# Time mix: the reciprocal root of the norm over heads as one power on GpSimd, in place of a root on ScalarE and a reciprocal on VectorE

## The chip, the cores and the metric

The kernel runs on one core of a Trainium2 chip. The metric is the device time of one execution in microseconds (us); lower is better. The core's engines are named as in the profile: PE is TensorE (PEld its weight loads), DVE is VectorE, ACT is ScalarE, POOL is GpSimd, SP is the sync engine, which only issues DMAs here. Each engine works through its own instructions strictly in the order in which they are written; between engines there are only semaphores.

## The reference, cut to what matters

Four blocks run over x of 16 x 256 tokens x 512 features: an attention (A), a wide attention (B), an RWKV block, and an attention with an MLP (E, F). The RWKV block is split in the kernel into time mix (C) and channel mix (D). What the change touches is the norm over each head of 16 features in the time mix:

```python
_, out = jax.lax.scan(step, s0, rkvw)            # s = a + w_t * s ; 256 steps
og = out.reshape(b, l, h, s_)                    # h = 32 heads of s_ = 16
m = og.mean(-1, keepdims=True)
va = ((og - m) ** 2).mean(-1, keepdims=True)
og = ((og - m) / jnp.sqrt(va + 1e-05)).reshape(b, l, e) * gn_w + gn_b
x1 = x + og * g @ Wo.T
```

Everything is float32. For one batch element there are 256 x 32 values of `va + 1e-05`; their reciprocal root is what is computed in another way.

## The kernel before, in words

**Turns and steps.** `time_mix` handles one batch element after another in a software pipeline. A turn `c` (18 of them, `TURNS = range(B + 2)`) works on three batch elements at once: the front (mixing, projections to v, decay, r, g, k) of element c, the scan over time of element c - 1, and the tail (head norm, gate, store) of element c - 2. So the tail runs in turns 2 to 17: sixteen times, fourteen of them beside a full front and a full scan. A turn has 32 half steps `s` on PE, DVE and ACT, and 16 steps on POOL and SP; POOL's step s stands for the half steps 2s and 2s + 1. The order within each engine is written out by hand by these numbers.

**The scan.** The 256 time steps are handled in pairs. An element has 16 units of four value rows each. For a unit, DVE multiplies k and v (`product_kv`, L1260), POOL adds the two steps of a pair (`add_pairs`, L1345), DVE scans over 128 pairs (`unit`, L1271), POOL multiplies the state by r (`multiply`, L1335), PE sums over the state's rows (`reduce`, L997), and DVE evicts every eight units (L1279). In its step s POOL does `multiply` of the unit before and `add_pairs` of the unit ahead, then whatever else the step holds. DVE's scan of unit N waits for `add_pairs` of N and, by its three buffers, for `multiply` of N - 3; it also waits for the decay that ACT writes to a bank every fourth unit (`decay_in`, L1072).

**The front's mixes.** Five times per turn PE makes a product (`up`, L897), DVE mixes (L1187), POOL adds (`add`, L1328) and PE projects (`plain_T`, L885). The fourth mix stands at half step 16 of DVE; its product `up(b, 3)` at half step 15 of PE. The fourth add is in POOL's step 9, the fifth in step 11, and PE's projection to the gate g waits for the fifth.

**The tail.** PE subtracts means (L1013), ACT squares (L1146), PE gives the variance (L1025, half step 12). DVE adds EPS into `s2`, a tile of 128 x 64 (L1291, half step 13). ACT takes the root of `s2` in place (L1149, half step 15); DVE takes its reciprocal (L1294, half step 16). ACT spreads it over the 16 features of each head into `sq_t` (L1152), PE turns that over (L1041, half step 18), DVE multiplies (L1300), ACT applies weight and bias (L1158), POOL multiplies by the gate (L1382, step 12), and SP stores. DVE's eviction of the gate in the same buffer (L1239, half step 25) waits for that multiplication.

**The layer norms.** The reciprocal root of a token's layer norm is made on POOL already, in `norm_rstd`: an add of EPS (L243) and a power with exponent -0.5 (L245), each on a tile of 128 x 2, against the constant tile `mhalf`.

Of the kernel before, what the change touches and what calls it, by code (L numbers as in the profile page):

```python
# [9 lines left out]
ALU = mybir.AluOpType  # L10
ACT = mybir.ActivationFunctionType
AX = mybir.AxisListType

P = 128
B = 16
T = 256
NT = T // P
# [4 lines left out]
RH = 32  # L22
# [51 lines left out]
def program(nc, d):  # L74
    PE, DVE, ACTE, POOL, SP = nc.tensor, nc.vector, nc.scalar, nc.gpsimd, nc.sync
    top = ExitStack()
    sig = Signals(nc, top)
    with top:
# [13 lines left out]
        mhalf = tile(top, "mhalf", [P, NT])  # L92
# [642 lines left out]
        def time_mix(x_in, z_out, weights, wts):  # L735
# [6 lines left out]
            with ctx:  # L742
# [7 lines left out]
                for t_ in (gn_w, gn_b):  # L750
# [20 lines left out]
                th = both(ctx, tile, "C_th", [P, 2, T])  # L771
# [22 lines left out]
                ld_v, st_v = [sig.dma(f"C_ld_v{i}") for i in range(NV)], sig.dma("C_st_v")  # L794
                xposed, w1mm, w2mm, mmp, tdmm, td2mm, cmm, cpmm, red, meaned, var, rbc = [
                    sig(f"C_{n}") for n in ("xposed", "w1mm", "w2mm", "mmp", "tdmm", "td2mm", "cmm", "cpmm", "red", "meaned", "var", "rbc")]
                xa_made, tx, v_made, tdt, w_log, w_put, w_made, r_made, thd, s0_put, sq, std, spreadr, zev = [
                    sig(f"C_{n}") for n in ("xa", "tx", "v", "tdt", "w_log", "w_put", "w", "r", "th", "s0_put", "sq", "std",
                                            "spreadr", "zev")]
                bn, agg, nrm, sxed, xi, mixed, ruk, rk, k_decayed, pv, g_made, cv, kv, scanned, yev, centred, veps, inverse, zn = [  # L800
                    sig(f"C_{n}") for n in ("bn", "agg", "nrm", "sxed", "xi", "mixed", "ruk", "rk", "k_decayed", "pv", "g", "cv", "kv", "scanned", "yev",
# [260 lines left out]
                def act_program():  # L1062
# [78 lines left out]
                    def tail(b, s):  # L1141
                        if s == 6:
                            ACTE.wait_ge(*centred(2 * b + 2))
                            if b:
                                ACTE.wait_ge(*rbc(2 * b))
                            ACTE.activation(sq_t[:, :, :], yT[b % 2][:, :, :], ACT.Square).then_inc(*sq.inc())  # L1146
                        elif s == 15:
                            ACTE.wait_ge(*veps(2 * b + 2))
                            ACTE.activation(s2[:, :], s2[:, :], ACT.Sqrt).then_inc(*std.inc())  # L1149
                        elif s == 16:  # L1150
                            ACTE.wait_ge(*inverse(b + 1))
                            ACTE.activation(sq_t[:, :, :].rearrange("p c t -> p (c t)").rearrange("p (k j h) -> p k j h", j=RS, h=GH),  # L1152
                                            s2[:, :].rearrange("p (k h) -> p k h", h=GH)[:, :, None, :].broadcast_to([P, NT * KC, RS, GH]),
                                            ACT.Copy).then_inc(*spreadr.inc())
                        elif s == 20:
                            ACTE.wait_ge(*zn(2 * b + 2))
                            for m in range(KC):
                                ins = ACTE.activation(zT[:, m, :], zT[:, m, :], ACT.Identity, scale=gn_w[:, m:m + 1], bias=gn_b[:, m:m + 1])  # L1158
                            ins.then_inc(*zev.inc())
# [16 lines left out]
                def dve_program():  # L1176
# [104 lines left out]
                    def tail(b, s):  # L1281
                        if s == 6:
                            for c2 in range(2):
                                DVE.wait_ge(*meaned(2 * b + c2 + 1))
                                DVE.tensor_tensor(chunk2(yT[b % 2], c2), chunk2(yT[b % 2], c2), as2(FB[c2]), ALU.subtract).then_inc(*centred.inc())
                        elif s == 13:
                            if b:
                                DVE.wait_ge(*spreadr(b))
                            for t in range(NT):
                                DVE.wait_ge(*var(2 * b + t + 1))  # L1290
                                DVE.tensor_scalar(s2[:, t * RH:(t + 1) * RH], FA[t][:, 0:RH], EPS, None, ALU.add).then_inc(*veps.inc())  # L1291
                        elif s == 16:
                            DVE.wait_ge(*std(b + 1))
                            DVE.reciprocal(s2[:, :], s2[:, :]).then_inc(*inverse.inc())  # L1294
                        elif s == 19:
                            if b:
                                DVE.wait_ge(*st(b))
                            for c2 in range(2):
                                DVE.wait_ge(*rbc(2 * b + c2 + 1))
                                DVE.tensor_tensor(chunk2(zT, c2), chunk2(yT[b % 2], c2), as2(FB[c2]), ALU.mult).then_inc(*zn.inc())  # L1300
# [24 lines left out]
                def pool_program():  # L1325
                    def add(b, i):
                        POOL.wait_ge(*mixed(10 * b + 2 * i + 2))
                        POOL.tensor_tensor(mf[i % 3][:, :, :], mf[i % 3][:, :, :], xaT[:, :, 1:T + 1], ALU.add).then_inc(*added.inc())  # L1328

                    def multiply(N):  # L1330
                        b, g = N // UN, N % UN // QN
                        POOL.wait_ge(*scanned(N + 1))
                        if N % (UN // 2) == 0:
                            POOL.wait_ge(*r_decayed(2 * b + N % UN // (UN // 2) + 1))
                        POOL.tensor_tensor(Vk[N % NV][:, :, :].rearrange("p j (t e) -> p j t e", e=2),  # L1335
                                           Sx[N % NX][:, :, :, None].broadcast_to([P, JQ, TP, 2]),
                                           rT[b % 2][:, g:g + 1, :].rearrange("p c (t e) -> p c t e", e=2).broadcast_to([P, JQ, TP, 2]),
                                           ALU.mult).then_inc(*multiplied.inc())

                    def add_pairs(N):  # L1340
                        v = Vk[N % NV]
                        POOL.wait_ge(*kv(N + 1))
                        if N >= NX:
                            POOL.wait_ge(*scanned(N - NX + 1))
                        POOL.tensor_tensor(Kp[N % NX][:, :, 1:TP], v[:, :, 0:T - 2:2], v[:, :, 1:T - 2:2], ALU.add).then_inc(*paired.inc())  # L1345

                    def decay_r(b, c2):
                        second = chunk2(rT[b % 2], c2)[:, :, 1:T:2]
                        POOL.wait_ge(*rk(2 * b + c2 + 1))
                        POOL.wait_ge(*w_made(b + 1))  # L1350
                        POOL.tensor_tensor(second, second, chunk2(wT, c2)[:, :, 0:T:2], ALU.mult).then_inc(*r_decayed.inc())

                    def add_pv(b, c2):
                        second = chunk2(cvT[b % 2], c2)[:, :, 1:T:2]
                        POOL.wait_ge(*pv(2 * b + c2 + 1))
                        POOL.tensor_tensor(second, second, pv_t[:, 2 * c2:2 * c2 + 2, :], ALU.add).then_inc(*cvp.inc())

                    ADD_AT = {2: 0, 3: 1, 4: 2, 9: 3, 11: 4}
                    norm_rstd(nst, 0, agg, nrm, rstd)
                    for c in TURNS:  # L1360
                        for s in range(UN):
                            before, ahead = units(c, s, 1), units(c, s, -1)
                            if before is not None:
                                multiply(before)
                            if ahead is not None:
                                add_pairs(ahead)
                            if 1 <= c <= B and s == 1:
                                decay_r(c - 1, 1)
                            if 1 <= c <= B and s == 5:
                                add_pv(c - 1, 1)  # L1370
                            if c < B and s in ADD_AT:
                                add(c, ADD_AT[s])
                            if c < B and s == 8:
                                POOL.wait_ge(*w_log(2 * c + 2))
                                if c >= 2:
                                    POOL.wait_ge(*w_put(KC * (c - 1)))
                                POOL.tensor_tensor(wl2[c % 2][:, :, :], wl[:, :, 0:T:2], wl[:, :, 1:T:2], ALU.add).then_inc(*w_pair.inc())
                            if c + 1 < B and s == 9:
                                norm_rstd(nst, c + 1, agg, nrm, rstd)
                            if c >= 2 and s == 12:  # L1380
                                POOL.wait_ge(*zev(c - 1))
                                POOL.tensor_tensor(zT[:, :, :], zT[:, :, :], gT[c % 2][:, :, :], ALU.mult).then_inc(*z_made.inc())  # L1382
                            if c < B and s == 13:
                                decay_r(c, 0)
                            if c < B and s == 15:
                                add_pv(c, 0)
# [727 lines left out]
```

## Time and profile before

| | |
|---|---|
| median of 3 runs | 4426.78 us (4422.47 to 4427.94) |
| profiled execution | 4419.5 us |
| its span | 4417.8 us |
| mean granted TensorE clock | 0.932 of full |
| busy, share of the span | PE 90%, PEld 72%, DVE 58%, ACT 40%, POOL 57% |
| time mix | about 1100 to 2460 us of the span |

The 1.7 us between the span and the execution's own time lie outside the span and don't change with the kernel's inside. Where a row names a releaser (`<-DVE C_S L1271`), the engine sat idle for the time given until that instruction was done. Tile names have their buffer numbers left out, so `C_s` is both the tile `s2` and the start states `s0`; a row's line tells them apart.

### The profile page before, as it was taken

Reading aid. Unit: us, or ns where it says so; the run is one execution under the profiler, and the core shown is the slowest. Engines: PE = TensorE matmul, PEld = TensorE weight load, DVE = VectorE, ACT = ScalarE, POOL = GpSimd, SP = SyncE. Lnnn points to the kernel's source line nnn. Section 1 sums busy time; section 2 is a strip of 40 time slices with the busy share of each in tenths; the row PEclk is TensorE's granted clock in tenths of the full one; section 3 lists DMA queues with packets and bytes.
Section 4 is the critical chain, followed back from the end, with each engine's and each line's share of the span. In section 5 each row is a group of like instructions: output and inputs, shape, how many; then the busy total and the mean of one; then the engine's idle time right before and its main releaser. Section 6 shows DMA issues by size and latency. Waiting matters only on the chain. (4 is left out here: it accounts for less than half of the span.)

```text
span 4417.8 us, 68982 instructions
## 1 busy us (share of the span) xinstructions
PE 3954.5 (90%) x24992; PEld 3199.5 (72%) x24992; DVE 2566.4 (58%) x5804; ACT 1756.8 (40%) x4451; POOL 2517.9 (57%) x2106
## 2 busy tenths in 40 slices
PE   6999996999789998999987699969999987999999
PEld 5777775898566666666664588757777767999998
DVE  5777664343477778777787466556767753121211
ACT  4666664332122222222222333346666653333332
POOL 3776765111388888888888466537777761111110
PEclk9999998999788898888887799979999988999999
DMA  4555443322345444444444222154444423000000
GB/s 130 126 126 125 122 125 91 123 86 68 74 120 138 113 128 133 122 133 120 126 129 124 91 67 68 48 135 121 121 121 121 121 72 103 27 22 20 30 20 20
DMA packets 312930, 431.54 MB, mean 98 GB/s; under 512 B 69808, under 2 KB 217776, under 8 KB 312592
## 3 DMA queue, kind: packets, MB, share of 16 engines
q1 hardware_dynamic: 305680, 401.96, 34.6%
q0 software_dynamic: 6912, 25.17, 1.4%
q8 instruction: 200, 3.28, 0.3%
q14 instruction: 138, 1.13, 0.1%
HBM read 267.64 MB, written 58.72 MB: 74 GB/s over the span
## 5 line engine op out<-in xcount | busy, mean ns | idle before, releaser
L1335 POOL TENSOR_TENSOR C_V<-C_S,C_rT 128x1024 f32<-128x1024 f32 x256 | 552.1, 2157 | 129.3 <-DVE C_S L1271 128.8
L697 POOL TENSOR_SCALAR A_s<-A_s,A_rsum 128x256 f32<-128x256 f32 x512 | 473.7, 942 | 206.2 <-DVE A_rsum L670 204.2
L697 POOL TENSOR_SCALAR E_s<-E_s,E_rsum 128x256 f32<-128x256 f32 x512 | 473.3, 942 | 188.5 <-DVE E_rsum L670 188.5
L2009 DVE TENSOR_TENSOR F_hp_lo<-F_h,F_hp_hi 128x512 fp32r<-128x512 f32 x128 | 89.6, 700 | 465.3 <-ACT F_hp_hi L1974 465.2
L1271 DVE TENSOR_TENSOR_SCAN C_S<-bank,C_K 128x512 f32<-128x512 f32 x256 | 310.6, 1213 | 45.5 <-POOL C_K L1345 35.2
L491 ACT ACTIVATE E_s<-E_s,E_smin 128x256 f32<-128x256 f32 x512 | 256.1, 502 | 194.5 <-DVE E_smin L584 190.1
L491 ACT ACTIVATE A_s<-A_s,A_smin 128x256 f32<-128x256 f32 x512 | 256.0, 502 | 194.4 <-DVE A_smin L584 188.1
L1260 DVE TENSOR_TENSOR C_V<-C_V,vbank 128x1024 f32<-128x1024 f32 x256 | 307.7, 1202 | 13.9 <-DMA C_V<-act_vT 13.9
L1345 POOL TENSOR_TENSOR C_K<-C_V 128x508 f32<-128x508 f32 x256 | 276.0, 1078 | 54.5 <-DVE C_V L1260 54.4
L997 PE MATMUL bank<-C_V,C_gather 128*32 128x256 f32 x2048 | 188.4, 433 | 74.4 <-DVE C_yT L1279 50.6
L584 DVE CUSTOM_DVE_ANT_0 E_s<-vbank,E_mb 128x256 f32<-128x256 f32 x512 | 194.4, 416 | 53.9 <-PE vbank L374 53.7
L584 DVE CUSTOM_DVE_ANT_0 A_s<-vbank,A_mb 128x256 f32<-128x256 f32 x512 | 194.5, 416 | 43.8 <-PE vbank L374 42.4
L2042 POOL TENSOR_TENSOR F_aTp_lo<-F_aT,F_aTp_hi 128x1024 fp32r<-128x1024 f32 x16 | 38.4, 2398 | 314.9 <-ACT F_aTp_hi L1992 314.9
L117 PE MATMUL bank<-w_pj_hi,F_hp_lo 128*128 128x512 f32 x512 | 202.2, 395 | 0.0
L117 PE MATMUL bank<-w_pj_hi,F_hp_hi 128*128 128x512 f32 x512 | 202.2, 395 | 0.0
L117 PE MATMUL bank<-w_pj_lo,F_hp_hi 128*128 128x512 f32 x512 | 201.8, 394 | 0.0
L385 PE MATMUL bank<-ident,E_s 128*128 128x128 f32 x1024 | 162.9, 283 | 38.5 <-POOL E_s L697 26.4
L385 PE MATMUL bank<-ident,A_s 128*128 128x128 f32 x1024 | 160.3, 280 | 35.4 <-POOL A_s L697 26.8
L1328 POOL TENSOR_TENSOR C_mix<-C_mix,C_xaT 128x1024 f32<-128x1024 f32 x80 | 174.4, 2180 | 24.1 <-DVE C_mix L1187 24.1
L385 PEld LDWEIGHTS bank<-ident,E_s 128*128 128x128 f32 x1024 | 116.8, 143 | 87.4 <-POOL E_s L697 49.8
L385 PEld LDWEIGHTS bank<-ident,A_s 128*128 128x128 f32 x1024 | 116.6, 141 | 84.0 <-POOL A_s L697 56.5
L997 PEld LDWEIGHTS bank<-C_V,C_gather 128*32 128x32 f32 x2048 | 46.5, 113 | 159.7 <-issue 121.9
(402 smaller groups left out, 12407.3 us busy)
## 6 DMA issues: line engine op xcount, KB each, us to landing
C_V<-act_vT SPq DMA_DIRECT2D x256, 512.0 KB
A_Qs<-A_QKp_hi SPq DMA_DIRECT2D x128, 128.0 KB, 2.5
A_Ks<-A_QKp_hi SPq DMA_DIRECT2D x128, 128.0 KB, 2.5
E_Ks<-E_QKp_hi SPq DMA_DIRECT2D x128, 128.0 KB, 2.5
E_Qs<-E_QKp_hi SPq DMA_DIRECT2D x128, 128.0 KB, 2.5
A_raw<-in_ctx SPq DMA_DIRECT2D x16, 512.0 KB, 4.1
A_whole<-in_xT SPq DMA_DIRECT2D x16, 512.0 KB, 5.2
A_Qs<-A_QKp_lo SPq DMA_DIRECT2D x64, 128.0 KB, 2.6
```

The costliest lines, as they stand in the source:

```text
L117: ins = PE.matmul(out, lhs[x], rhs[y], start=first and i == 0 and j == 0, stop=last and i == n - 1 and j == 2)
L385: ins = PE.transpose(tb[:, kt * T + t * P:kt * T + (t + 1) * P], sm[h % NS][:, t, kt * P:(kt + 1) * P], ident[:, :])
L491: ins = ACTE.activation(sm[h % NS][:, t, :], sm[h % NS][:, t, :], ACT.Exp, scale=-1.0, bias=smin_t[:, t, h:h + 1], accum_out=ssum[:, t, h: ...
L584: DVE.tensor_tensor_reduce(out=sm[h % NS][:, t, :], in0=sb[h % 2][:, t * T:(t + 1) * T], in1=mb[b % 2][:, :], scale=1.0, scalar=FMAX, op0= ...
L697: POOL.tensor_scalar(sm[h % NS][:, t, :], sm[h % NS][:, t, :], rsum_t[:, t, h:h + 1], None, ALU.mult).then_inc(*normed.inc())
L997: ins = PE.matmul(YB[32 * j:32 * (j + 1), G % 2 * T:(G % 2 + 1) * T], gather[:, q, :], Vk[N % NV][:, j, :], start=q == 0, stop=q == QN - 1)
L1260: DVE.tensor_tensor(Vk[N % NV][:, :, :], Vk[N % NV][:, :, :], kb[g // 2][:, None, g % 2 * T:(g % 2 + 1) * T].broadcast_to([P, JQ, T]), ALU ...
L1271: DVE.tensor_tensor_scan(Sx[N % NX][:, :, :].rearrange("p j t -> p (j t)"), WB[:, :], Kp[N % NX][:, :, :].rearrange("p j t -> p (j t)"), 0 ...
L1328: POOL.tensor_tensor(mf[i % 3][:, :, :], mf[i % 3][:, :, :], xaT[:, :, 1:T + 1], ALU.add).then_inc(*added.inc())
L1335: POOL.tensor_tensor(Vk[N % NV][:, :, :].rearrange("p j (t e) -> p j t e", e=2), Sx[N % NX][:, :, :, None].broadcast_to([P, JQ, TP, 2]), r ...
L1345: POOL.tensor_tensor(Kp[N % NX][:, :, 1:TP], v[:, :, 0:T - 2:2], v[:, :, 1:T - 2:2], ALU.add).then_inc(*paired.inc())
L2009: DVE.tensor_tensor(hp[n % NH][1][:, :, :], hf[n % 2][:, :, :], hp[n % NH][0][:, :, :].bitcast(F32), ALU.subtract).then_inc(*lo_h.inc())
```

## The change

The root on ACT and the reciprocal on DVE are gone, with the semaphore between them. POOL gets one instruction in its step 7, behind `multiply` and `add_pairs` of that step: `s2` to the power -0.5 in place, by a two-operand instruction over 128 x 64 whose second operand is one column of `mhalf`, broadcast. It waits for the same signal `veps` of DVE, and gives the signal `inverse` for which ACT's spread at half step 16 waits. Nothing else moves.

```diff
-                        elif s == 15:
-                            ACTE.wait_ge(*veps(2 * b + 2))
-                            ACTE.activation(s2[:, :], s2[:, :], ACT.Sqrt).then_inc(*std.inc())
...
-                        elif s == 16:
-                            DVE.wait_ge(*std(b + 1))
-                            DVE.reciprocal(s2[:, :], s2[:, :]).then_inc(*inverse.inc())
...
+                            if c >= 2 and s == 7:
+                                POOL.wait_ge(*veps(2 * (c - 1)))
+                                POOL.tensor_tensor(s2[:, :], s2[:, :], mhalf[:, 0:1].broadcast_to([P, NT * RH]), ALU.pow).then_inc(*inverse.inc())
```

## Rows read from the trace of the kernel before

**Rows 1.** Busy time of each engine in stretches of the time mix; PEclk behind POOL.
```profile
1301.10:2338.00 1036.90, 952.30 (x5052) 665.02 (x5052) 821.13 (x1118) 264.64 (x612) 890.99 (x584) 0.88 0.47 126
...
1693.90:1702.00 8.10, 8.10 (x29) 4.87 (x25) 4.26 (x6) 5.41 (x8) 6.64 (x5) 0.53 0.34 80
```

**Rows 2.** The removed reciprocal: duration min/median/max in ns, first and last start.
```profile
L1294 DVE RECIPROCAL C_s<-C_s x16: 544/552/553, 1301.2 to 2446.6; 128x64 f32<-128x64 f32 x16
```

**Rows 3.** Waits of DVE from 1301.1 to 2338: total us, times, longest.
```profile
DVE C_gT L1239 <- POOL C_zT L1382: 47.1, 13, 3.7
DVE C_s L1294 <- ACT C_s L1149: 46.3, 13, 4.1
```

**Rows 4.** Waits of POOL in the same stretch.
```profile
POOL C_V L1335 <- DVE C_S L1271: 116.0, 52, 4.3
POOL C_K L1345 <- DVE C_V L1260: 28.7, 29, 2.9
```

**Rows 5.** POOL's groups in the same stretch, shapes kept apart: busy us, mean ns.
```profile
L1335 POOL TENSOR_TENSOR C_V<-C_S,C_rT 128x1024 f32<-128x1024 f32 x208 | 448.9, 2158 | 116.3 <-DVE C_S L1271 116.0
...
L245 POOL TENSOR_TENSOR C_rstd<-C_rstd,mhalf 128x2 f32<-128x2 f32 x13 | 9.2, 707 | 1.1
L243 POOL TENSOR_SCALAR C_rstd<-C_agg 128x2 f32<-128x2 f32 x13 | 2.8, 219 | 0.0
```

**Rows 6.** POOL in order of time, one turn: start, us, instruction, idle before.
```profile
1696.41 2.15 POOL L1335 TENSOR_TENSOR C_V<-C_S,C_rT 128x1024 f32<-128x1024 f32 x1
...
1699.50 1.05 POOL L1377 TENSOR_TENSOR C_wl<-C_wl 128x512 f32<-128x512 f32 x1
1704.15 2.15 POOL L1335 TENSOR_TENSOR C_V<-C_S,C_rT 128x1024 f32<-128x1024 f32 x1 [3.61 <-DVE C_S L1271]
1706.65 1.03 POOL L1345 TENSOR_TENSOR C_K<-C_V 128x508 f32<-128x508 f32 x1 [0.35 <-DVE C_V L1260]
...
1714.77 2.36 POOL L1335 TENSOR_TENSOR C_V<-C_S,C_rT 128x1024 f32<-128x1024 f32 x1 [0.86 <-DVE C_S L1271]
1718.62 1.03 POOL L1345 TENSOR_TENSOR C_K<-C_V 128x508 f32<-128x508 f32 x1 [1.49 <-DVE C_V L1260]
1719.61 2.17 POOL L1328 TENSOR_TENSOR C_mix<-C_mix,C_xaT 128x1024 f32<-128x1024 f32 x1
...
1724.83 2.35 POOL L1382 TENSOR_TENSOR C_zT<-C_zT,C_gT 128x1024 f32<-128x1024 f32 x1
```

**Rows 7.** ACT in order of time, the same turn.
```profile
1699.30 1.28 ACT L1149 ACT_TABLE_LOAD   x1
1700.59 0.26 ACT L1149 ACTIVATE C_s<-C_s 128x64 f32<-128x64 f32 x1
...
1702.79 1.04 ACT L1152 ACTIVATE C_sq<-C_s 128x1024 f32<-128x1024 f32 x1
```

**Rows 8.** DVE in order of time, the same turn.
```profile
1701.35 1.60 DVE L1187 SCALAR_TENSOR_TENSOR C_mix<-vbank,c_L_xattn_maa_stack,C_sx 128x256 f32<-128x256 f32 x4
...
1706.49 1.22 DVE L1271 TENSOR_TENSOR_SCAN C_S<-bank,C_K 128x512 f32<-128x512 f32 x1
```

**Rows 9.** PE in order of time, the same turn; the last row is the next turn's.
```profile
1698.25 3.78 PE L897 MATMUL vbank<-C_tx,w_maa_w2a 32*128 32x256 f32 x8
...
1707.48 2.05 PE L1041 MATMUL bank<-ident,C_sq 128*128 128x128 f32 x16
...
1721.84 3.72 PE L885 MATMUL vbank<-C_mix,w_Wg 128*128 128x256 f32 x16 [1.39 <-POOL C_mix L1328]
...
1775.58 1.99 PE L897 MATMUL vbank<-C_tx,w_maa_w2a 32*128 32x256 f32 x8
```

**Rows 10.** The last two tails: POOL in turn 16, ACT and DVE in turn 17.
```profile
2416.03 2.15 POOL L1335 TENSOR_TENSOR C_V<-C_S,C_rT 128x1024 f32<-128x1024 f32 x1 [0.70 <-DVE C_S L1271]
...
2446.34 0.26 ACT L1149 ACTIVATE C_s<-C_s 128x64 f32<-128x64 f32 x1 [2.60 <-DVE C_s L1291]
2446.63 0.55 DVE L1294 RECIPROCAL C_s<-C_s 128x64 f32<-128x64 f32 x1 [0.32 <-ACT C_s L1149]
```

More of the change, by code:

```diff
@@ L796, in time_mix @@
                     sig(f"C_{n}") for n in ("xposed", "w1mm", "w2mm", "mmp", "tdmm", "td2mm", "cmm", "cpmm", "red", "meaned", "var", "rbc")]
-                xa_made, tx, v_made, tdt, w_log, w_put, w_made, r_made, thd, s0_put, sq, std, spreadr, zev = [
-                    sig(f"C_{n}") for n in ("xa", "tx", "v", "tdt", "w_log", "w_put", "w", "r", "th", "s0_put", "sq", "std",
+                xa_made, tx, v_made, tdt, w_log, w_put, w_made, r_made, thd, s0_put, sq, spreadr, zev = [
+                    sig(f"C_{n}") for n in ("xa", "tx", "v", "tdt", "w_log", "w_put", "w", "r", "th", "s0_put", "sq",
                                             "spreadr", "zev")]
```

## The prediction, made before the changed kernel was run

> **What bounds the kernel now.** I read the busy times by stretch first. Over the 13 turn lengths from 1301.1 to 2338.0 a turn lasts 1036.9 / 13 = 79.8 us, and in it PE is busy 73.3 us, POOL 68.5, DVE 63.2, ACT 20.4 [rows 1]. No engine is full, two come close: POOL has 11.2 us of idle time in a turn, PE 6.5. Then the waits, to see where the idle time lies. DVE waits 46.3 us in 13 turns for the root on ACT, 3.6 us a turn, and as much again, 47.1, for POOL's gate multiplication [rows 3]. POOL's own waits are all for DVE, 116.0 + 28.7 = 144.7 us, 11.1 a turn [rows 4]. So POOL and DVE pass the lead to each other; the question is which of POOL's idle spots the new instruction can use. Last, the order of time around half step 15, one turn in full; the other full turns look alike to about 0.1 us except for two, named below.
>
> There ACT loads a table (1.28 us), takes the root (0.26), and loads a table again before its next exponential [rows 7]; DVE stands still until 1700.88. POOL has run without a gap up to 1700.55 and then idles 3.61 us, because the scan of unit 8 stands on DVE behind the reciprocal and the fourth mix [rows 6, 8]. After that POOL has three short gaps, 0.35 + 0.86 + 1.49 = 2.70 us, before the fifth add at 1719.61, and none from there to the gate multiplication at 1724.83, for which DVE waits [rows 6, 3]. PE waits for that fifth add as well [rows 9].
>
> **What is removed.** Per tail: a root of 0.26 us and two table loads of 1.28 us on ACT [rows 7], and a reciprocal of 0.55 us on DVE with its wait [rows 2, 3]. ACT is idle three quarters of the turn, so its 2.8 us count only through the engines that wait for it. On DVE the fourth mix could in principle begin 3.84 us of wait and 0.5 us of reciprocal earlier. But it needs `up(b, 3)` from PE, which runs from 1698.25 to 1702.03 at a granted clock of 0.53, the lower of PE's two levels (1.2 GHz) [rows 9, 1]. The mix is four instructions of 0.4 us, and two of them need the second half of that product: they can't end before 1702.03 + 0.8 = 1702.83, where the mix ends at 1702.95 now [rows 8]. The removed wait is covered by PE: 0.1 us a turn is all that it returns. In twelve of the fourteen full turns the product lies like this. In the other two (one is in the last row of group 9: 1.99 us at full clock) it is done 1.1 us before the reciprocal begins, and there some 2.3 us come back. Together 12 x 0.1 + 2 x 2.3 + 0.5 for turn 16 = 6 us, if POOL lets it through.
>
> The Trainium skill (ScalarE: Activation LUTs, Table sets) says that an exponential followed by a root costs two table loads, about 5.3 us. The trace shows the two loads at 1.28 us each without more, and the gain by the page's figure, if all of it were on the path, would be an estimate of 16 x 5.3 = 85 us.
>
> **What is added.** One power on POOL, 128 x 64, sixteen times. It waits for nothing: POOL's `add_pairs` just ahead of it in step 7 needs a product that DVE makes behind its adds of EPS. Its price is the whole question, since the trace has a power only on 128 x 2: 707 ns, against 219 ns for the add of EPS on a tile of the same size [rows 5].
> - Low end: only the fixed part of the 707 ns is special, and each further column costs what a product costs, 2158 / 1024 = 2.1 ns [rows 5]: 0.71 + 62 x 0.0021 = 0.84 us.
> - High end: all of it is by column, 707 / 2 = 354 ns: 64 x 0.354 = 22.6 us.
> - Between them: an ordinary small instruction costs 0.22 us, and what is left, 488 ns for two columns, is the power's arithmetic, 244 ns a column: 0.22 + 64 x 0.244 = 15.8 us.
>
> I take 15.8. The nearest row is the same operation on the same engine, and nothing but its arithmetic sets it apart from the 219 ns row beside it; a fixed start of 488 ns for arithmetic alone would need another explanation. It may still be that columns overlap when there are many, which a row with two can't show; that is why the low end keeps a chance.
>
> The Trainium skill (GPSIMD Engine Reference, Elementwise side-by-side cycle accounting) paces two-operand elementwise work by its read port, about 2.6 cycles of 1.2 GHz an element. The product's 2.1 ns a column agrees; for a power the 707 ns row doesn't. By the page's rule the 64 columns would take 0.14 us, an estimate, and the time would be that of the cheap power below.
>
> **Where the 15.8 us go.** The power stands ahead of the `multiply` that starts at 1696.41. That one, `add_pairs` and the decay's pair sum (ending at 1700.55) move to 1716.35, and `multiply` of unit 8, which started at 1704.15, starts then: 12.2 us later, the 3.61 us of idle time being used up. The three gaps, 2.70 us, close too, since DVE by then leads: its scan of unit 9 needs the `add_pairs` that now ends at 1699.5 + 15.8 = 1715.3, where it started at 1706.49, 8.8 us late, less than POOL [rows 8]. So the fifth add, the gate multiplication, PE's projection to g and DVE's eviction of g all come 15.8 - 3.61 - 2.70 = 9.5 us late [rows 6, 9], and from there the turn runs on as before. The spread on ACT moves from 1702.79 to 1712.2, and the turn-over on PE from 1707.48 to 1713.3: 5.8 us, inside the 9.5 [rows 7, 9]. As a check from the other side, POOL's busy time would be 68.5 + 15.8 = 84.3 us in a turn of 89.3.
>
> Sum: 14 full turns x 9.5 = 133.0. In turn 16 POOL works without a break but for 0.70 us after it [rows 10]: 15.1. In turn 17 nothing else runs, and the power stands in the chain for a root and a reciprocal that took from 2446.34 to 2447.18: 15.8 - 0.84 = 15.0 [rows 10]. Together +163. The profiled execution took 4419.5 us, which gives 4583; it lay 7.3 us under the median, and against the median of 4426.8 the forecast is 4590 us, +3.7%.
>
> By the same formula a power of p us costs 14 x (p - 6.3) + (p - 0.7) + (p - 0.84) once p is over 6.3: p = 12 gives 4529, p = 18 gives 4625, the high end of 22.6 gives 4700.
>
> **Rivals.**
> - Cheap power, no change: 0.84 us, or anything up to 6.3, goes into the idle time in front of 1704.15 and the gaps behind it. What remains is the 6 us returned: 4421 us, -0.13%. For it: a fixed start can't be excluded. Against it: the 219 ns row.
> - Half price: many columns overlap, some 9 us for the tile. 14 x 2.7 + 8.3 + 8.2 = 54: 4481 us.
> - Faster, the other side: the power is cheap and PE doesn't cover the removed wait, since it moves up itself or holds its full clock at `up(b, 3)`. Then DVE gains up to 3.6 + 0.5 us in each turn [rows 2, 3], 14 x 4.1 = 57: 4369 us at most, in between for a part. It decides from a power under 2.7 us (6.3 less the 3.6 that DVE would come earlier). For it: in two turns the product was early. Against it: PE runs without a gap here, for reasons that don't involve the root.
> - Worse than forecast: PE, which idles some 9 us more in each turn, is granted the lower level in more places than the one at 1693.9 to 1702.0 [rows 1]; each further `up` there costs 1.8 us more (3.78 against 1.99) [rows 9]. One more in each turn would be 14 x 1.8 = 25: 4615 us. Nothing in the rows above speaks for it or against it but that the level does change within a turn.
>
> **How the numbers follow.** A measurement of this kernel tells a change from none at about 0.2%, 9 us. Power of 12 us and more (the forecast, and its worse form): 0.52. Between 7 and 12: 0.18. Cheap, within 9 us: 0.22. Cheap with a gain over 9 us: 0.08. So slower 0.70, same 0.22, faster 0.08. The range has to reach from the cheap case to the dear one: 4415 to 4640, leaving out the real gain and prices over 19 us. The likeliest case alone has 4529 to 4630.
>
> **What would show it.** The power's duration, over 12 us, is the first thing to read; POOL busy about 16 us more in each turn; the 3.61 us wait of POOL at L1335 and the waits for L1260 and L1271 behind it gone; DVE's wait for L1382 grown from 3.6 us, or in its place waits for L1345; the turn, by the starts of two spreads, 89 us. On ACT no table load inside the time mix. If the power takes under 6 us, the forecast is wrong in its first term, and the time should be within 9 us of before; a gain beyond that would mean that PE's product wasn't the cover.

## The result and the profile after

The changed kernel takes 4517.69 us in the median of 4 runs (4508.77 to 4520.73), the kernel before, with one run more than above, 4424.62 (4420.41 to 4427.94). It is slower by 93 us by the medians, and in the profiled executions by 97.0 us of span (4514.8 against 4417.8). The ratio on record is 1.0222, with a 95% interval of 1.0202 to 1.0242; the quotient of the two medians, 1.0210, lies in it. Forecast were 4590, +163, in a range of 4415 to 4640.

First the power itself, by its line: duration min/median/max in ns, first and last start, and who waited for it.

```profile
L1369 POOL TENSOR_TENSOR C_s<-C_s,mhalf x16: 10530/10533/10547, 1304.6 to 2534.6; 128x64 f32<-128x64 f32 x16
...
  ACT C_sq L1149: 127.1, 16
```

It takes 10.5 us, where 15.8 were forecast, always to within 0.02 us. The busy time over 13 turns answers to the first row of [rows 1]: PE, PEld, DVE, ACT, POOL, then PEclk.

```profile
1315.19:2422.36 1107.17, 1002.76 (x5051) 693.88 (x5053) 834.33 (x1101) 226.62 (x573) 1031.30 (x599) 0.84 0.46 118
```

A turn has become 1107.17 / 13 = 85.2 us long, 5.4 more; POOL is busy 79.3 of it, 10.8 more, and PEclk went from 0.88 to 0.84. The waits, three of DVE's four largest and all of POOL's, answer to [rows 3, 4]. Ahead of them are two lines of the kernel before from the stretch of [rows 3].

```profile
DVE C_S L1271 <- POOL C_K L1345: 21.9, 9, 2.9
DVE C_mix L1187 <- PE vbank L897: 1.0, 2, 0.8
```

```profile
DVE C_S L1268 <- POOL C_K L1339: 61.0, 19, 4.0
DVE C_mix L1184 <- PE vbank L897: 54.2, 38, 3.4
...
DVE C_gT L1236 <- POOL C_zT L1379: 44.1, 13, 3.9
```

```profile
POOL C_V L1329 <- DVE C_S L1268: 56.4, 32, 2.7
POOL C_K L1339 <- DVE C_V L1257: 18.4, 6, 3.1
```

POOL's waits for DVE fell from 144.7 us to 74.8: half of its idle time has been filled. DVE's wait for the root, 46.3 us, is gone, and in its place the same fourth mix waits for PE's product `up(b, 3)`, twice a turn, once for each half of it. The 54.2 us hold a few waits of an earlier mix, too; before, the mixes waited 1.0 us in all for these products. DVE's scans wait for POOL's `add_pairs` 61.0 us where it was 21.9, and the wait for the gate multiplication is about what it was (44.1 against 47.1). One turn in order of time on POOL, and PE beside it, answer to [rows 6, 9]:

```profile
1729.12 10.55 POOL L1369 TENSOR_TENSOR C_s<-C_s,mhalf 128x64 f32<-128x64 f32 x1
1739.61 2.16 POOL L1329 TENSOR_TENSOR C_V<-C_S,C_rT 128x1024 f32<-128x1024 f32 x1
...
1743.70 2.15 POOL L1329 TENSOR_TENSOR C_V<-C_S,C_rT 128x1024 f32<-128x1024 f32 x1
...
1756.47 2.18 POOL L1322 TENSOR_TENSOR C_mix<-C_mix,C_xaT 128x1024 f32<-128x1024 f32 x1
...
1761.70 2.36 POOL L1379 TENSOR_TENSOR C_zT<-C_zT,C_gT 128x1024 f32<-128x1024 f32 x1
```

```profile
1730.88 3.78 PE L897 MATMUL vbank<-C_tx,w_maa_w2a 32*128 32x256 f32 x8
...
1740.80 2.05 PE L1041 MATMUL bank<-ident,C_sq 128*128 128x128 f32 x16 [0.56 <-ACT C_sq L1149]
...
1749.03 9.84 PE L885 MATMUL bank<-C_mix,w_Wr 128*128 128x256 f32 x32 [1.03 <-POOL C_mix L1322]
```

No idle time is given anywhere on POOL from the power to the gate multiplication: the 3.61 us ahead of the `multiply` of unit 8 and the three gaps behind it have been used up, as foretold. What was not foretold in the main case is PE's last row. The projection to r takes 9.84 us, and took 7.17 in the turn shown before. The turns differ, too, by the starts of the gate multiplication and by their windows:

```profile
1678.38 2.37 POOL L1379 TENSOR_TENSOR C_zT<-C_zT,C_gT 128x1024 f32<-128x1024 f32 x1
...
1761.70 2.36 POOL L1379 TENSOR_TENSOR C_zT<-C_zT,C_gT 128x1024 f32<-128x1024 f32 x1
...
1849.04 2.35 POOL L1379 TENSOR_TENSOR C_zT<-C_zT,C_gT 128x1024 f32<-128x1024 f32 x1
```

```profile
1656.37:1739.69 83.32, 74.48 (x395) 51.82 (x397) 63.99 (x85) 17.48 (x44) 79.31 (x47) 0.88 0.47 122
1739.69:1827.02 87.33, 79.97 (x387) 55.01 (x388) 64.60 (x85) 17.37 (x45) 79.37 (x47) 0.80 0.45 114
...
1747.69:1755.69 8.00, 6.97 (x23) 5.43 (x20) 7.72 (x8) 0.18 (x1) 7.92 (x7) 0.58 0.52 129
1787.69:1803.69 16.00, 14.65 (x49) 9.54 (x48) 13.24 (x20) 1.78 (x3) 15.78 (x10) 0.57 0.34 96
```

A turn of 83.3 us and one of 87.3 follow each other through the stage: seven of the first kind (the last of them 82.0) and six of the second. POOL and DVE do the same work in both; the granted clock is 0.88 in one and 0.80 in the other. The long one lies near the lower level (1.2 GHz) in more and longer stretches: the last two rows are its projection to r, 9.84 us against 8.85 in the short turn, and 16 us around its third mix at 0.57, nearly all at the lower level.

The long turn also shows how that reaches POOL. Just ahead of the power, DVE stands for PE's variance, and POOL then for the product that DVE makes behind it:

```profile
1813.24 0.19 DVE L1288 TENSOR_SCALAR C_s<-vbank 128x32 f32<-128x32 f32 x1 [5.31 <-PE vbank L1025]
...
1815.46 1.03 POOL L1339 TENSOR_TENSOR C_K<-C_V 128x508 f32<-128x508 f32 x1 [3.07 <-DVE C_V L1257]
```

In the short turn DVE's wait there is 1.27 us and POOL has none. POOL's idle time is 7.9 us in the long turn and 3.9 in the short one; the difference is the 4.0 us.

### The profile page after: what moved, and what is told of

It reads as the page before. It is cut to its first block and busy times, and to the rows that moved or that the text cites. A ratio compares the mean times of both kernels' runs of the same rounds, so it can differ in the third digit from the quotient of the medians.

```text
span 4514.8 us, 68934 instructions
## 1 busy us (share of the span) xinstructions
PE 4015.6 (89%) x24992; PEld 3235.4 (72%) x24992; DVE 2579.0 (57%) x5788; ACT 1711.6 (38%) x4403; POOL 2691.4 (60%) x2122
## 5 line engine op out<-in xcount | busy, mean ns | idle before, releaser
L1369 POOL TENSOR_TENSOR C_s<-C_s,mhalf 128x64 f32<-128x64 f32 x16 | 168.6, 10535 | 10.2 <-DVE C_s L1288 10.2
```

Source lines behind the costliest of these rows:

```text
L1369: POOL.tensor_tensor(s2[:, :], s2[:, :], mhalf[:, 0:1].broadcast_to([P, NT * RH]), ALU.pow).then_inc(*inverse.inc())
```

## The experiments

Ratios are against the kernel before, run beside it on the same chip; where a gain or loss in us is given with them, it is by the ratio. "Turn" is the mean of 13 turns in the profile, by the starts of the gate multiplication; it is 79.8 us before and 85.1 after.

**1. What the price alone does: a product in place of the power.** The norm is not computed.

```diff
-  POOL.tensor_tensor(s2[:, :], s2[:, :], mhalf[:, 0:1].broadcast_to(...), ALU.pow)...
+  POOL.tensor_tensor(s2[:, :], s2[:, :], mhalf[:, 0:1].broadcast_to(...), ALU.mult)...
```

> The power on GpSimd is replaced by a product with the same operands in the same place; the norm over heads is thereby not computed. It keeps everything of the change but the price: about 0.3 us instead of 10.5. Theory (the whole loss is the power's time on GpSimd, and PE covers the wait that was removed on VectorE): within 9 us of the kernel before, about 6 us under it. Rival (the power also costs by where it stands or by what waits for it): clearly slower than before. Second rival (the removed wait was on the path): 25 to 57 us faster than before.

Ratio 1.0002 (0.9990 to 1.0014), turn 79.7 us. The whole loss is gone and nothing is gained. Its line and DVE's wait at the fourth mix:

```profile
L1369 POOL TENSOR_TENSOR C_s<-C_s,mhalf x16: 284/296/323, 1302.6 to 2450.0; 128x64 f32<-128x64 f32 x16
```

```profile
DVE C_mix L1184 <- PE vbank L897: 45.2, 26, 3.6
```

45.2 us of waiting for PE stand where 46.3 us of waiting for the root stood [rows 3]. The removed wait had been covered nearly to its full size. So the loss comes from the power's duration: an instruction of 0.3 us in the same place, with the same waits before and behind it, costs nothing.

**2. The root left out of the kernel before,** the reciprocal kept: the same question from the other side.

```diff
-  ACTE.activation(s2[:, :], s2[:, :], ACT.Sqrt).then_inc(*std.inc())     # and its wait
-  DVE.wait_ge(*std(b + 1))
+  DVE.wait_ge(*veps(2 * b + 2))
   DVE.reciprocal(s2[:, :], s2[:, :]).then_inc(*inverse.inc())
```

> The kernel before with the root on ScalarE left out: the reciprocal stays on VectorE and waits for nothing but its own add, no table is loaded. Theory (PE's product covers the wait): within 9 us of the kernel before. Rival (the wait of 3.6 us a turn was on the path): 14 x 3.6 = 50 us faster, in part 25.

Ratio 0.9995 (0.9983 to 1.0007), turn 79.9 us. Two table loads and a root a turn, and a wait of 3.6 us a turn on DVE, are worth nothing that can be measured.

**3. The price by size.** A row of powers and products ahead of the kernel before.

```diff
+  for k in (1, 2, 4, 8, 16, 32, 64, 128):
+      for t, op in ((tp, ALU.pow), (tm, ALU.mult)):
+          POOL.wait_ge(*done(n)); n += 1
+          POOL.tensor_tensor(t[:, 0:k], t[:, 0:k], mhalf[:, 0:1].broadcast_to([P, k]), op).then_inc(*done.inc())
```

> The kernel before with a row of GpSimd instructions ahead of it, each waiting for the one before: the power and the product with a broadcast operand over 128 x 1, 2, 4, 8, 16, 32, 64 and 128, and one power over 128 x 64 whose exponents are a full tile. If the price is a fixed part and one by column, the two known points (707 ns for 2 columns, 10535 ns for 64) give 158.5 ns a column and 390 ns fixed: 1 column 0.55 us, 16 columns 2.9, 32 columns 5.5, 128 columns 20.7. If the columns are taken in groups, the small ones lie above that line. The product: under 0.5 us at every size. A full tile of exponents: the same 10.5 us.

```profile
2.78 0.58 POOL L266 TENSOR_TENSOR psz<-psz,mhalf 128x1 f32<-128x1 f32 x1
...
3.70 0.71 POOL L266 TENSOR_TENSOR psz<-psz,mhalf 128x2 f32<-128x2 f32 x1
...
6.13 1.63 POOL L266 TENSOR_TENSOR psz<-psz,mhalf 128x8 f32<-128x8 f32 x1
...
11.38 5.41 POOL L266 TENSOR_TENSOR psz<-psz,mhalf 128x32 f32<-128x32 f32 x1
...
17.19 10.52 POOL L266 TENSOR_TENSOR psz<-psz,mhalf 128x64 f32<-128x64 f32 x1
27.79 0.29 POOL L266 TENSOR_TENSOR msz<-msz,mhalf 128x64 f32<-128x64 f32 x1
28.16 20.73 POOL L266 TENSOR_TENSOR psz<-psz,mhalf 128x128 f32<-128x128 f32 x1
48.97 0.40 POOL L266 TENSOR_TENSOR msz<-msz,mhalf 128x128 f32<-128x128 f32 x1
49.44 10.54 POOL L269 TENSOR_TENSOR psz<-psz,esz 128x64 f32<-128x64 f32 x1
```

The power is a straight line from 1 to 128 columns: (20.73 - 0.58) / 127 = 0.159 us a column over a start of 0.4 us. It doesn't matter whether the exponents are one broadcast column or a full tile (10.54). A product on the same 64 columns takes 0.29 us. By column the product costs (0.40 - 0.29) / 64 = 1.7 ns, and the power about 90 times as much. The Trainium skill (GPSIMD Engine Reference, Elementwise side-by-side cycle accounting) gives two-operand work about 2.6 cycles an element, at the page's 1.2 GHz an estimate of 2.2 ns; the product here lies somewhat below it.

**4. Half the power:** 32 of the 64 columns; the other half stays without its root.

```diff
-  POOL.tensor_tensor(s2[:, :], s2[:, :], ..., ALU.pow)
+  POOL.tensor_tensor(s2[:, 0:RH], s2[:, 0:RH], ..., ALU.pow)
```

> The power is made over 32 of the 64 columns; the other half stays without its root. Duration between 5.3 and 5.6 us if the price goes by column with a small fixed part, 10 us if it does not. Theory of the slack (6.3 us of GpSimd's idle time take it in): within 9 us of the kernel before. Rival (any time on GpSimd costs in full, 14 x 5.3 = 75 us): about 4500 us. Rival (half of the loss): about 4471 us.

```profile
L1369 POOL TENSOR_TENSOR C_s<-C_s,mhalf x16: 5418/5427/5448, 1305.7 to 2462.2; 128x32 f32<-128x32 f32 x16
```

The duration is as expected; the ratio is 1.0030 (1.0019 to 1.0041), 13 us by the ratio, just outside the 9 us. The turn is 80.2 us, 0.4 more than before. The last two tails, where the prediction left hardly any room (by its formula 4.7 and 4.6 us), cost 2.5 and 3.4 us. Half the price costs a seventh of the loss: most of it does go into idle time.

**5. One and a half powers,** the price as it was forecast.

```diff
   POOL.tensor_tensor(s2[:, :], s2[:, :], ..., ALU.pow).then_inc(*inverse.inc())
+  POOL.tensor_tensor(pow2[:, :], two[:, :], mhalf[:, 0:1].broadcast_to([P, RH]), ALU.pow)...
```

The two tiles are scratch; `two` is filled once, ahead of the turns.

> The changed kernel with a second power over 128 x 32 on scratch behind the first: 10.5 + 5.4 = 16.0 us on GpSimd a tail, about the price that was forecast. By the prediction's formula 14 x (16.0 - 6.3) + 15.3 + 15.2 = 166 us over the kernel before, about 4583 on this measure's 4417. If the surplus seen at 10.5 us (5.4 us a turn where the formula has 4.2) comes on top, 14 x 1.2 = 17 more, 4600. If the slack of 6.3 us were wrong instead, by what the half power showed (13 us at 5.4 us), the sum would be off by a constant of the same 10 to 17 us, so this run tests the slope: 5.4 us more on GpSimd than the changed kernel must cost 16 x 5.4 = 87 us more than it.

Ratio 1.0366 (1.0341 to 1.0391), 161 us; turn 88.6 us, and each of twelve turns lies between 88.6 and 88.8. The formula gave 166. Against the short turns of the changed kernel, 83.3 us, the 5.4 us of further power cost 5.3: the slope is one. The intercept follows: a turn on which POOL decides is 88.6 - 16.0 = 72.6 or 83.3 - 10.5 = 72.8 us plus the power, and becomes longer than the 79.8 us of before at 7.0 us.

One part of the expectation missed. Against the changed kernel as a whole the 5.4 us were to cost 16 x 5.4 = 87 us; by the two ratios they cost 64. The 23 us between them are the changed kernel's six long turns, 4.0 us each: with the longer power no turn is of that kind.

**6. The power one step later,** at the place where POOL used to stand idle.

```diff
-  if c >= 2 and s == 7:     # the power, behind multiply and add_pairs
+  if c >= 2 and s == 8:     # the power, behind multiply, add_pairs and the pair sum of the decay
```

> The full power, one step of GpSimd later: behind the multiply, the pair add and the pair sum of the decay of step 8, right where GpSimd stood idle for the scan of unit 8. GpSimd's sum of work is the same, so if only that counts the time is that of the changed kernel within 10 us. The pair add of unit 9 is no longer late, so VectorE's scan of unit 9 does not wait for it; but the spread on ScalarE and PE's turn-over come 4.1 us later still. If PE, held by the turn-over, is what sets the extra over the formula, the time rises by up to 14 x 4 = 56 us over the changed kernel; if the scan's wait sets it, it falls by 15 us or more.

Ratio 1.0228 (1.0209 to 1.0247): the changed kernel again, to within some 12 us by the two intervals. One step later makes no difference that these runs can tell; the loss of up to 56 us by the turn-over and the gain of 15 us or more by the scan's wait did not come. (Its profiled execution, 4552 us, lay 30 us over its median, so that its turns are not used.)

**7. Why every second turn is 4 us longer: PE's thin stretches filled.** Ten idle products at two places where PE stands waiting.

```diff
+  if 2 <= c < B and s == 4:
+      PE.wait_ge(*mixed(10 * c + 1))
+      for _ in range(10):
+          PE.matmul(FB[0][:, 0:P], mean[:, :], ident[:, :], start=True, stop=True)
+  if 2 <= c < B and s == 20:
+      PE.wait_ge(*zn(2 * (c - 2) + 1))
+      for _ in range(10):
+          PE.matmul(FB[0][:, 0:P], mean[:, :], ident[:, :], start=True, stop=True)
```

> The changed kernel with ten idle products of 128 x 128 on PE at half step 4 and ten at half step 20 of each full turn, into a bank that is free then, where PE stands waiting just before its clock is granted at the lower level. Theory (every second turn is 4 us longer because the lower level takes in the projection to r and the first mixes): if PE's idle time there is what the lower level follows, those turns go to 83.3 us, 7 x 4 = 28 us less than the changed kernel. Rival (the longer turns have another cause, or the filling comes at the wrong place): the time of the changed kernel, or up to 2.6 us a turn more, 36 us.

Ratio 1.0177 (1.0154 to 1.0200) against the changed kernel's 1.0222 (1.0202 to 1.0242): 20 us less, where 28 were foretold, with more work in the kernel. The first twelve turns all have 83.3 us, which is the plainer evidence. The projection to r in one of them, and the window around it:

```profile
1741.35 7.17 PE L885 MATMUL bank<-C_mix,w_Wr 128*128 128x256 f32 x32 [0.70 <-POOL C_mix L1330]
```

```profile
1742.00:1750.00 8.00, 7.09 (x39) 5.55 (x37) 7.61 (x10) 1.91 (x5) 8.00 (x6) 1.00 0.51 125
```

The clock stays at its full level there (2.4 GHz) and the projection takes 7.17 us instead of 9.84 or 8.85, after PE had worked through what used to be a wait. The lower level has not gone altogether: in the same turn the ten products of half step 4 take 3.97 us. Those of half step 20, just ahead of the projection, take 2.50. Both places were filled at once, so the run does not tell which of the two counts.

**8. The same in the kernel before,** at half step 4 alone, in two sets of runs.

> The kernel before with the ten idle products at half step 4 alone. If the low stretch at 1671 to 1679 follows PE's wait there, it goes or shortens, and the turn gains up to 2 us of product time, though only where PE is on the path: 0 to 28 us less than before. Rival (the products only add time): up to 14 x 1.3 = 18 us more.

> The kernel before with the ten idle products at half step 4, once more and in more rounds, since the run with eight more products gave less (0.9982). If the first result holds, 0.996 to 0.998 of the kernel before; if it was chance, 0.999 to 1.000.

Ratios 0.9972 (0.9956 to 0.9988) and 0.9969 (0.9956 to 0.9982), turn 78.6 us: this version beats both kernels, by 13 us the one before. PE's busy time rose and the stage got shorter; first the window of the kernel before, then that of the filled one:

```profile
1303.00:2320.00 1017.00, 932.40 (x4941) 650.98 (x4940) 808.35 (x1102) 256.69 (x597) 872.99 (x572) 0.88 0.48 127
```

```profile
1303.00:2320.00 1017.00, 955.63 (x5294) 686.71 (x5292) 815.78 (x1113) 259.62 (x605) 886.12 (x582) 0.91 0.47 127
```

The rows of PE show where the lower level went. First the kernel before in one turn, then the filled one in the same turn; the last row of each is the window in which the clock is low, PEclk behind POOL:

```profile
1672.68 1.08 PE L997 MATMUL bank<-C_V,C_gather 128*32 128x256 f32 x8 [2.99 <-DVE C_yT L1279]
1673.69 3.77 PE L1013 MATMUL bank<-C_yT,C_mean 128*128 128x256 f32 x8
...
1671.00:1677.00 6.00, 4.32 (x16) 2.76 (x16) 5.94 (x9) 0.00 (x0) 6.00 (x4) 0.50 0.51 205
```

```profile
1662.43 4.13 PE L1058 MATMUL bank<-ident,C_mean 128*128 128x128 f32 x20 [0.39 <-DVE C_mix L1191]
...
1667.06 1.99 PE L1013 MATMUL bank<-C_yT,C_mean 128*128 128x256 f32 x8
...
1663.00:1666.00 3.00, 3.00 (x16) 3.00 (x16) 3.00 (x7) 0.00 (x0) 3.00 (x3) 0.50 0.52 128
```

In slices of 1 us the clock is at 0.50 from 1671 to 1677 before, and from 1663 to 1666 in the filled kernel. So the lower level is still there, but it is shorter and lies on the idle products, and the work behind them is done at the full level. The ten products take 4.1 us of PE, not the 1.3 us that the expectations put them at. They hold up what stands behind them by 4.4 us where the wait was 2.99, and these two groups then take 2.6 us (0.64 and 1.99) instead of 4.9 (1.08 and 3.77).

**9. PE's cover taken away.** Eight more idle products at half step 13, with the root and without it.

```diff
   elif s == 13:
       PE.wait_ge(*tdt(b + 1))
+      if b >= 2:
+          for _ in range(8):
+              PE.matmul(FB[0][:, 0:P], mean[:, :], ident[:, :], start=True, stop=True)
```

> The kernel before with ten idle products of PE at half step 4, as in the run that filled there alone, and eight more at half step 13, ahead of the small products of the decay, behind which the clock falls at 1695 to 1706. Theory (the lower level follows PE's thin stretches, and can be kept away by filling): the product up(b, 3) takes 1.99 us instead of 3.78; since the root on ScalarE now is what the fourth mix waits for, the gain over the first filling is small, 0 to 15 us: 0.994 to 0.997 of the kernel before. Rival: the eight products only add their 1 us, 14 us more than the first filling, 1.000.

> The same two fillings in the kernel before with the root on ScalarE left out. It tells what the removed wait is worth once PE's cover is gone. If the filling keeps the full clock at up(b, 3), VectorE's fourth mix can start 2 to 3 us earlier than with the root: 14 x 2 to 3 = 28 to 42 us under the run with both fillings and the root. If the filling does not reach that product, the two are the same within 9 us.

With the root 0.9982 (0.9969 to 0.9994), without it 0.9972 (0.9960 to 0.9985). The product `up(b, 3)` took 1.99 us in both, as meant. Both expectations missed all the same. With the root, the eight further products gained nothing over the first filling (0.9972 and 0.9969), where 0.994 to 0.997 was foretold. And without it the 28 to 42 us did not come: the difference is 0.1%, inside the intervals. DVE's largest wait with the root and its wait for the load of v, and then its waits without the root:

```profile
DVE C_s L1301 <- ACT C_s L1156: 57.7, 13, 4.4
...
DVE C_V L1267 <- DMA C_V<-act_vT: 0.9, 3, 0.3
```

```profile
DVE C_gT L1243 <- POOL C_zT L1386: 37.4, 11, 3.7
DVE C_s L1295 <- PE vbank L1028: 29.5, 25, 2.9
DVE C_mix L1191 <- PE vbank L897: 27.7, 13, 2.1
...
DVE C_V L1264 <- DMA C_V<-act_vT: 21.2, 24, 1.7
```

Even at the full clock the fourth mix still waits for its product 2.1 us a turn. It does start 2.3 us earlier than with the root, counted from the adds of EPS, and what DVE does next then waits for something else: the multiplications of k and v (L1264) stand for the load of v, 21.2 us where it was 0.9 with the root. Of the 57.7 us for the root, 27.7 + 20.3 = 48.0 have come back as these two waits.

**10. Half the power, with the fillings of half steps 4 and 20.**

> The power over 32 of the 64 columns (5.4 us; the other half without its root) with the fillings of half steps 4 and 20. It measures the slack with the clock held. Slack of 6.3 us a turn: the turns have the 78.4 us that the first filling gave without any power, or 1 us more for the second filling, and only the last two tails cost, 9 us: about 0.999 of the kernel before. If the slack is smaller, say 4 us, the turns are 1.4 us longer: 20 us more, 1.004.

Ratio 0.9999 (0.9985 to 1.0012), turn 79.6 us, 1.0 over the version filled at half step 4 alone. The second filling takes 2.5 us of PE, and DVE's wait for the load of v, 0.6 and 5.1 us in the two profiles of the version filled at half step 4, is now this:

```profile
DVE C_V L1265 <- DMA C_V<-act_vT: 25.8, 14, 3.9
```

Either could be the 1.0 us. The run doesn't tell them from a slack below 6.3 us.

## Why the prediction was right and where it missed

**The direction and the bound: right.** The power goes on POOL, whose idle time takes in the first part of it, and delays the fifth add and the gate multiplication by the rest. The product in its place (1) takes all of the loss away, a further half power costs its full duration (5), and half of it costs little (4). Of the signs that were named, the 3.61 us wait and the gaps behind it are gone, DVE's wait for `add_pairs` grew, and ACT loads no table in the time mix; POOL's busy time rose by 10.8 us a turn instead of 16, and the turn went to 85 us instead of 89.

By its own chances, the forecast came out in its second case. The likeliest, a power of 12 us and more with 4529 to 4630 us (0.52), did not come; a power between 7 and 12 us had 0.18. That the direction is right needed no more than a price above 7.0 us.

**The removed wait is covered by PE: right, and shown twice.** Neither the product in the power's place (1) nor the root left out (2) moves the time, and in (1) the same mix waits as long for PE. The foretold 6 us were not seen: the interval of (1) ends at 4 us of gain, that of (2) at 8. The runs with PE at full clock (9) show that the cover is deeper than was said. There the fourth mix starts 2.3 us earlier and still nothing follows, since by the waits of the profile the load of v stands behind it. The rival of a real gain (14 x 4.1 us) took for granted that a fourth mix that starts earlier makes the turn shorter; where it did start earlier, the turn did not get shorter by what could be measured.

**The term that was mis-sized: 15.8 us for the power, measured 10.5.** The step "an ordinary small instruction costs 0.22 us, and what is left is the power's arithmetic, 244 ns a column" failed. By size (3) 0.4 us are there at once and a column costs 159 ns. The argument that a fixed start of its own needs another explanation was too strong: 0.17 us of start that are taken for arithmetic raise the slope of two columns by 85 ns, a third of the 244. With 10.5 us the prediction's own formula gives 14 x 4.2 + 9.8 + 9.7 = 79 us, 4506, against 93 us more and 4517.69 measured.

**The slack: 7.0 us, forecast 6.3.** From runs at two prices (5) a turn on which POOL decides is 72.8 us plus the power. That is 14 x 0.7 = 10 us less than the formula. The trace of the kernel before has the reason: the prediction took its 3.61 + 2.70 us from one turn and said that the others look alike to about 0.1 us, and they don't. Four turns have 2.3 us ahead of the `multiply` that had 0.86 there; the first row is the gap of 3.61 in one of them, the second that longer one:

```profile
1543.82 2.13 POOL L1335 TENSOR_TENSOR C_V<-C_S,C_rT 128x1024 f32<-128x1024 f32 x1 [3.59 <-DVE C_S L1271]
...
1556.07 2.36 POOL L1335 TENSOR_TENSOR C_V<-C_S,C_rT 128x1024 f32<-128x1024 f32 x1 [2.26 <-DVE C_S L1271]
```

Between the place of the power and the gate multiplication POOL is idle for 6.3 to 7.9 us in twelve of the 13 turns, and for 6.7 us on the mean. A turn less this idle time of its own is 72.8 to 72.9 us in nine of the 13, the same 72.8 that the two prices give. So the power takes up the whole idle time of its own turn, however long it is. The remaining 0.3 us were not traced, and the bend at 7.0 us is not sharp: half a power, 5.4 us, already made the turns 0.4 us longer (4).

**The clock: a rival, and it came in part.** "PE is granted the lower level in more places" was put at 14 x 1.8 us; it came in six turns of 13 with 4.0 us each, 24 us. The filling (7) takes those turns back to 83.3 us, and the rows show no other way than the clock by which more work on PE could shorten a turn; so the granted clock made them long, and PE's waits there have to do with it. The path was not only the `up` that the rival named (3.78 against 1.99): PE's variance came late for DVE, and DVE's product for POOL's `add_pairs`. Why every second turn and not each is open: the long turn hands on a schedule in which PE meets the next wait otherwise, but no run tests that.

**The sum, again,** by the starts of the gate multiplications in the two profiles. The time mix itself began 4.6 us later in the profile of the changed kernel (its first load of start states at 1125.6 us against 1121.0), and nothing ahead of it has changed. The first tail's adds of EPS came another 3.7 us late, ahead of any power: DVE waited 5.08 us for PE's variance there, as in a long turn. The power costs 14 x (10.5 - 7.0) = 49 us in the full turns, the six long turns 24 more, and the last two tails 8.9 and 8.4, by the formula 9.8 and 9.7. The last of the 13 turns is 1.3 us short of the others. Together 97, where the two spans differ by 97.0; without the 4.6 us it is 93.

## What to carry to other kernels

An operation's price on GpSimd has to be known at the size that will be used: a row with two columns gives the start and the slope in one number, and the two ends that it leaves open can lie on both sides of no change. Idle time that is to take up a new instruction has to be read in all turns, not in one. Before a wait is removed, ask what the waiting instruction needs next; here the operand behind the root came from PE at the same moment, a load stood behind that, and a wait of 3.6 us a turn was worth nothing. What a delay does to PE's granted clock can be as large as the delay: in a long turn it was 4.0 us where the power itself cost 3.5.

## What was not expected of the hardware

A power on GpSimd costs 159 ns a column of 128 x 1 over a start of 0.4 us, from 1 to 128 columns; a further column of a product costs a ninetieth of that. And ten idle products on PE, 4.1 us of its time, placed in a wait, made the kernel before 0.3% faster (0.9972 and 0.9969); twenty at two places made the changed one about 0.45% faster. In the rows shown they did not keep the lower level away but took it on themselves, and the work behind them ran at the full level.
